# First layer's expert shares stored by blocks of 1024 tokens, second layer's routing done batch by batch inside the attention loop

## The edit

The first layer's store of the shares becomes one DMA for each block of 1024 tokens, issued when that block's shares are ready; the rows of ones are stored first. The stage ends when the ones and block 0 have landed; blocks 1 to 3 count on another semaphore, for which the expert stage waits before it loads the shares of its second block. In the second layer the routing stage is gone. The attention loop takes the steps of the routing of one batch into free places of its one shared PSUM bank (attention's result of batch b-1 is complete in batch b, its logits are formed there, and its shares in batch b+1), and the last batch's routing follows the loop. Exponentials replace the sigmoid. The router's weights are loaded with the attention's constants. The buffer of the weighed values is halved to make room. The first unit's weights, which the routing stage had loaded, are now loaded at the start of the expert stage, after an added clearing of the semaphores. The rest of the diff passes a flag `routed` through the steps.

```diff
-def store_shares(nc, keep, ctx, block, ident, comb, comb_ready, columns, send, sends):
-
-
-    combT = ctx.enter_context(nc.sbuf_tensor(keep.tag + "s_combT", [P, N], F32))
+def store_shares(nc, keep, ctx, block, ident, comb, comb_ready, columns, combT, ones_rows, repeats, share):
+
+
     ones = ctx.enter_context(nc.sbuf_tensor(keep.tag + "s_ones", [P, T], F32))
     ps = keep.ps
-    s = semaphores(nc, keep, keep.tag + "_store", "t_ready t_copied ones_set sent")
+    s = semaphores(nc, keep, keep.tag + "_store", "t_ready t_copied ones_set sent sent_later")
 
     @block.sync
     def _(sp):
-        sp.wait_ge(s.t_copied, B)
         sp.wait_ge(s.ones_set, 1)
-        for out, in_ in send(combT, ones):
-            sp.dma_start(out, in_).then_inc(s.sent, 16)
-        sp.wait_ge(s.sent, 16 * sends)
+        for b in range(B):
+            sp.dma_start(share[share.shape[0] - ones_rows:, b * T:b * T + T], ones[0:ones_rows, :]).then_inc(s.sent, 16)
+        for blk in range(NBLK):
+            tokens = slice(BLOCK * blk, BLOCK * blk + BLOCK)
+            sp.wait_ge(s.t_copied, STEPS * (blk + 1))
+            sp.dma_start(share[0:columns * repeats, tokens].rearrange("(e r) t -> e r t", r=repeats),
+                         combT[0:columns, tokens].unsqueeze(1).broadcast_to([columns, repeats, BLOCK]))\
+                .then_inc(s.sent_later if blk else s.sent, 16)
+        sp.wait_ge(s.sent, 16 * (B + 1))
 
     @block.tensor
     def _(pe):
@@ -717,9 +722,11 @@
             act.wait_ge(s.t_ready, i + 1)
             nc.scalar.copy(combT[0:columns, T * i:T * i + T], ps[0:columns, i % 2, :]).then_inc(s.t_copied, 1)
 
-    @block.vector
-    def _(dve):
-        nc.vector.memset(ones[:], 1.0).then_inc(s.ones_set, 1)
+    @block.gpsimd
+    def _(pool):
+        nc.gpsimd.memset(ones[:], 1.0).then_inc(s.ones_set, 1)
+
+    return s.sent_later, 16 * (NBLK - 1)
...
+                if first.ident_dram is None:
+                    sp.sem_inc(first.loaded, 16)
+                    sp.dma_start(first.raw[:], w_dram[0]).then_inc(first.loaded, 16)
                 load_first(0)
                 load(0, 0, 1, None)
                 load(0, 0, 2, None)
...
                         hold(sp, share_read, STEPS * (unit + 1), s.held)
+                        if later:
+                            sp.wait_ge(*later)
                         load_first(blk + 1)
...
+def attend_and_route(nc, keep, ident, router_dram, share_dram, columns, w_dram, wo_dram, rope_dram, ident_dram, mask_dram,
+                     spread_dram, parts_dram, peaks_dram):
 
...
-        weighed = sb("weighed", [P, 2, T])
+        weighed = sb("weighed", [P, T])
...
+            def store_share(r):
+                hold(sp, s.combT_copied, r + 1, s.held)
+                sp.dma_start(share_dram[:, ds(r * T, T)], vT[0:columns, :]).then_inc(s.share_stored, 16)
+
...
+            def route_T(r):
+                pe.wait_ge(s.xT_lo, 2 * r + 2)
+                for n, (a, x) in enumerate((a, x) for c in range(DC) for a, x in split_products(
+                        wrh[:, c, :], wrl[:, c, :], keep.xTh[:, c, ds(r * T, T)], keep.xTl[:, c, ds(r * T, T)])):
+                    last = nc.tensor.matmul(ps[0:columns, SHARED, :], a, x, start=n == 0, stop=n == 3 * DC - 1)
+                last.then_inc(s.lt_ready, 1)
+
+            def logits_back(r):
+                pe.wait_ge(s.lt_copied, r + 1)
+                for t in range(QT):
+                    last = nc.tensor.transpose(ps[:, SHARED, P * t:P * t + columns], vT[0:columns, P * t:P * t + P],
+                                               ident[0:columns, 0:columns])
+                last.then_inc(s.l_ready, 1)
+
+            def comb_T(r):
+                pe.wait_ge(s.comb_ready, r + 1)
+                for t in range(QT):
+                    last = nc.tensor.transpose(ps[0:columns, SHARED, P * t:P * t + P], comb[:, t, :], ident[:])
+                last.then_inc(s.combT_ready, 1)
+
+            def shared_bank(b, p, f, scored, last, more, routed):
...
+                    if f == 0 and routed:
+                        logits_back(b - 2)
+                    if f == 2 and routed:
+                        pe.wait_ge(s.l_copied, b - 1)
                     if f == 2 and last:
...
+                    if f == 10 and routed:
+                        if more:
+                            pe.wait_ge(s.proj_read, 4 * b + 8)
+                        else:
+                            pe.wait_ge(s.peaks_copied, group(b, 1 if scored else 0))
+                        comb_T(b - 2)
...
+                    if f == 10 and last:
+                        route_T(b - 1)
...
+                route_T(B - 1)
+                logits_back(B - 1)
+                pe.wait_ge(s.l_copied, B)
+                comb_T(B - 1)
...
             def copy_weighed(b, g):
                 act.wait_ge(s.av_ready, 3 * group(b, g) + 3)
-                wait(act, s.sums_moved, 16 * group(b, g))
-                act.wait_ge(packed[g % 2], 16 * (2 * b + g // 2 + 1))
-                nc.scalar.copy(weighed[:, g % 2, :], ps[:, 6, :]).then_inc(s.av_copied, 1)
-
-            def values(b, half):
+                act.wait_ge(s.sums_moved, 16 * (group(b, g) + 1))
+                act.wait_ge(packed[1 - g % 2], 16 * (2 * b + (g + 1) // 2 + 1))
...
+            def exponentials(r):
+                act.wait_ge(s.l_copied, r + 1)
+                nc.scalar.activation(gates[:], gates[:], ACT.Exp, scale=-1.0)
+                nc.scalar.activation(expd[:], shifted[:], ACT.Exp).then_inc(s.expd, 1)
+
...
+            def shift(r):
+                logits = ps[:, SHARED, :].rearrange("p (t e) -> p t e", t=QT)
+                dve.wait_ge(s.l_ready, r + 1)
+                link(r, 1, nc.vector.tensor_reduce(peak[:], logits[:, :, 0:E1], AX.X, ALU.max))
+                nc.vector.tensor_copy(gates[:], logits[:, :, E1:E1 + 2])
+                nc.vector.tensor_tensor(shifted[:], logits[:, :, 0:E1], wide(peak[:]), ALU.subtract).then_inc(s.l_copied, 1)
+
+            def shares(r):
+                hold(dve, s.expd, r + 1, s.held)
+                for t in range(QT):
+                    last = nc.vector.max(top8[:, t, :], expd[:, t, :])
+                link(r, 2, last)
+                for t in range(QT):
+                    last = nc.vector.match_replace(marked[:, t, :], top8[:, t, :], expd[:, t, :], -1.0)
+                link(r, 3, last)
+                link(r, 4, nc.vector.scalar_tensor_tensor(marked[:], marked[:], 0.0, expd[:], ALU.is_lt, ALU.mult))
+                link(r, 5, nc.vector.tensor_reduce(total[:], marked[:], AX.X, ALU.add))
+                link(r, 6, nc.vector.reciprocal(total[:], total[:]))
+                nc.vector.tensor_tensor(comb[:, :, 0:E1], marked[:], wide(total[:]), ALU.mult)
+                link(r, 7, nc.vector.tensor_scalar(gates[:], gates[:], 1.0, None, ALU.add))
+                nc.vector.reciprocal(comb[:, :, E1:E1 + 2], gates[:]).then_inc(s.comb_ready, 1)
+
+            def step(b, p, scored, weighed, last, more, routed):
                 for f in range(FILLS):
...
+                    if routed and p == 0 and f == 1:
+                        shift(b - 2)
+                    if routed and p == 0 and f == 9:
+                        shares(b - 2)
...
+                later = store_shares(nc, keep, ctx, block, first.ident, comb, comb_ready, E0, combT,
+                                     share.shape[0] - E0 * REPS0, REPS0, share)
+        expert_layer(nc, keep, UNITS0, False, ins["units0"], share_rows, None, first, later)
 
...
-        first = first_loads(nc, keep, outer, 3 * D, ins["ident"])
-        with ExitStack() as ctx:
-            logits = ctx.enter_context(nc.sbuf_tensor("logits1", [P, NT, columns], F32))
-            comb = ctx.enter_context(nc.sbuf_tensor("comb1", [P, NT, columns], F32))
-            with nc.Block() as block:
-                l_copied = route_logits(nc, keep, ctx, block, ins["router1"], ins["units1"][0], columns, logits, first)
-                comb_ready = share_softmax(nc, keep, ctx, block, logits, l_copied, comb)
-                store_shares(nc, keep, ctx, block, first.ident, comb, comb_ready, columns, send, 1)
+        ident = outer.enter_context(nc.sbuf_tensor("moe1_ident", [P, P], F32))
+        attend_and_route(nc, keep, ident, ins["router1"], share, columns, *keep.attention)
+        clear_semaphores(nc, keep)
+        first = First(raw=outer.enter_context(nc.sbuf_tensor("moe1_raw_first", [P, 3 * D], F32)), ident=ident,
+                      ident_dram=None, loaded=semaphores(nc, keep, keep.tag, "first_weights_loaded")[0])
         expert_layer(nc, keep, UNITS1, True, ins["units1"], share_rows, out, first)
```

More of the change, by code:

```diff
@@ L63, in __init__ @@
         self.tag = None
+        self.attention = None
 def semaphores(nc, keep, stage, names):
@@ L818, in share_groups, with expert_layer @@
     return [(s.ready, 1)]
[L821 to L871, removed]
```

(73 more changed lines are left out.)

51 lines of the change are left out of this document (38 added, 13 removed).

## The program it belongs to

```
# layer 0: 16 experts, top 2 of the best groups, plus one shared expert with share 1
out = shared + sum_e combine[:, e] * (silu(x @ w1[e]) @ w2[e])
# layer 1
x = layernorm(x + causal_attention(x))            # 16 heads of 16
probs = softmax(x @ router_w.T)                   # 64 experts
top_vals, top_idx = top_k(probs, 8); top_vals /= sum(top_vals)
comb = zeros.at[token, top_idx].add(top_vals)     # the shares
out = sum_e comb[:, e] * (silu(x @ g_e) * (x @ u_e)) @ d_e
      + sigmoid(x @ shared_gate) * shared(x)
```

## Where the time went without the edit

| | us |
|---|---|
| time, median of 3 runs | 2995.15 (2977.1 to 2999.16) |
| the profiled execution's own time | 2993.65 |
| its span | 2991.7 |
| busy: PE / DVE / ACT / POOL | 2542.2 (85%) / 1653.1 (55%) / 1214.3 (41%) / 632.6 (21%) |
| routing, layer 0 (from the last piece of attention's result to the first work of the experts) | 469.00 to 551.77 |
| attention 1 ends, experts 1 start | 1798.77, 1860.71 |

### Its profile

The page is one execution under the profiler, slowest core; times in us unless marked ns, Lnnn a source line. Parts: engine busy times, 40 slices in busy tenths (PEclk is TensorE's granted clock), DMA queues, the critical chain, the costliest instruction groups (busy, mean ns, idle before and its releaser), DMA issues. The chain is left out here.

```text
span 2991.7 us, 42936 instructions
## 1 busy us (share of the span) xinstructions
PE 2542.2 (85%) x11856; PEld 1892.6 (63%) x11856; DVE 1653.1 (55%) x3766; ACT 1214.3 (41%) x2402; POOL 632.6 (21%) x784
## 2 busy tenths in 40 slices
PE   7778774599999993877777764999999999999997
PEld 5555553487878782444444333888788878887886
DVE  5776764366666665766666533444454454445444
ACT  3443441254545551444444422433333333333332
POOL 1112110000000001333333210333233333333332
PEclk8889886799999996878777666999999999999999
DMA  2000000654545454444444301333343334333332
GB/s 108 8 14 7 7 0 14 122 147 116 145 116 144 111 133 111 107 116 113 108 107 107 88 24 57 111 115 112 97 124 113 110 93 129 111 115 100 113 110 76
DMA packets 116402, 281.25 MB, mean 94 GB/s; under 512 B 23131, under 2 KB 24411, under 8 KB 115419
## 3 DMA queue, kind: packets, MB, share of 16 engines
q1 hardware_dynamic: 116301, 280.14, 34.6%
HBM read 237.31 MB, written 34.11 MB: 91 GB/s over the span
## 5 line engine op out<-in xcount | busy, mean ns | idle before, releaser
L1246 POOL TENSOR_TENSOR moe1e_scaled<-moe1e_silu,moe1e_share 128x512 f32<-128x512 f32 x256 | 332.3, 1298 | 717.6 <-ACT moe1e_silu L1107 717.6
L1154 DVE TENSOR_TENSOR moe1e_act<-ps,moe1e_scaled 128x512 f32<-128x512 f32 x264 | 182.5, 691 | 494.6 <-POOL moe1e_scaled L1246 494.6
L1009 PE MATMUL ps<-xT_high,moe1e_guh 128*128 128x512 f32 (+1 forms) x1056 | 413.9, 392 | 17.4 <-DVE moe1e_gul L1141 16.1
L1009 PE MATMUL ps<-xT_low,moe1e_guh 128*128 128x512 f32 (+1 forms) x1056 | 412.1, 390 | 0.0
L1009 PE MATMUL ps<-xT_high,moe1e_gul 128*128 128x512 f32 (+1 forms) x1056 | 411.9, 390 | 0.0
L1123 ACT CAST moe1e_acth<-moe1e_act 128x512 fp32r<-128x512 f32 x264 | 164.1, 622 | 477.9 <-DVE moe1e_act L1154 477.9
L1773 DVE CUSTOM_DVE_ANT_0 ps<-ps,c_causal 128x384 f32<-128x384 f32 (+3 forms) x512 | 241.1, 514 | 178.5 <-PE ps L1482 166.4
L1680 ACT ACTIVATE c_probs<-ps 128x512 f32<-128x512 f32 (+1 forms) x384 | 192.1, 524 | 294.6 <-PE ps L1495 292.4
L1009 PEld LDWEIGHTS ps<-xT_high,moe1e_guh 128*128 128x128 f32 x1056 | 199.0, 188 | 63.0 <-issue 18.9
L1107 ACT ACTIVATE moe1e_silu<-ps 128x512 f32<-128x512 f32 x264 | 157.9, 598 | 193.8 <-PE ps L1009 193.8
L1164 DVE TENSOR_TENSOR moe1e_actl<-moe1e_act,moe1e_acth 128x512 fp32r<-128x512 f32 x264 | 181.8, 689 | 95.0 <-ACT moe1e_acth L1123 94.6
(11 more groups left out here) (252 smaller groups left out, 5079.6 us busy)
## 6 DMA issues: line engine op xcount, KB each, us to landing
moe1e_share<-share SPq DMA_DIRECT2D x256, 256.0 KB, 3.7
moe1e_raw<-in_units SPq DMA_DIRECT2D x128, 384.0 KB, 3.0
moe0e_share<-share SPq DMA_DIRECT2D x92, 512.0 KB
moe0e_raw<-in_units SPq DMA_DIRECT2D x92, 256.0 KB, 3.6
parts<-c_high SPq DMA_DIRECT2D x64, 256.0 KB, 3.3
c_q_stack<-parts SPq DMA_DIRECT2D x64, 192.0 KB, 3.5
c_k_stack<-parts SPq DMA_DIRECT2D x64, 192.0 KB, 4.5
parts<-c_low SPq DMA_DIRECT2D x32, 256.0 KB, 3.3
```

The source lines that it names most:

```text
L1009: last = nc.tensor.matmul(ps[:, 2 * h + part, :], a, x[:, c, ds(blk * BLOCK + h * T, T)], start=c == 0 and n == 0, stop=c == DC - 1 and n ...
L1154: nc.vector.tensor_tensor(act_all[:, k, h, :], ps[:, 2 * h + 1, :], scaled[:, h, :], ALU.mult)\
L1246: nc.gpsimd.tensor_tensor(scaled[:, h, :], silu[:, h, :], shares[:, T * h:T * h + T], ALU.mult)\
```

## A guess before measuring

Where the change acts, the kernel was taken as bound by chains running while other engines idle. Terms of -15, -40 and +23 us sum to -32 us, giving 2963 us, 8 times in 10 between 2935 and 2990.

## Timing with the edit

Run time stayed within half a per cent, down by 0.36%.

The changed kernel takes 2979.92 us (median of 20 runs, 2974.91 to 2986.33) against 2992.58 us before (20 runs): ratio 0.9964, 95% interval 0.9954 to 0.9974, so 0.4% faster.

The account below looks back on a forecast made before the run.

Parts of the forecast that it names:

- three terms: First layer -15 us, second layer's routing behind attention -40 us, routing moved into the attention loop +23 us; sum -32 us.
- First layer, forecast -15 us: Storing the first layer's shares by blocks gains 15 us, taken between 8 and 25 us.
- the expected moment: First layer's routing stage should end near 527 us, as a block of 0.72 MB takes about 8 us to store.
- the 8 us case: First layer: the load of the shares waits for all stores of blocks 1 to 3, so the gain is 8 us.
- The second layer's tail, forecast -40 us: Between second-layer attention and the experts' first cast, 22 of 61.9 us are left: gain 40 us.
- An eighth of the work: Second layer's tail: only the last batch's routing stays behind the loop, 7.9 us.
- the store: Second layer's tail: about 7.5 us for the store and the stage's end together.
- the first weights: Second layer's tail: at most 4.8 us of waiting for them, as the old router's start waited.
- the clearing: Second layer's tail: 2 us for the added clearing, a guess.
- The loop, forecast +23 us: Second layer's attention loop: seven batches' routing enters it, charged 3.3 us a batch, 23 us in all.
- The way given for a slower kernel: Attention loop: in-order engines delay each other at shared-bank hand-overs, 9 us a batch, losing 63 us; kernel about 3003 us.

## Looking back

### Why the prediction was wrong

The main cause of the measured outcome: the routing that was moved into the second layer's attention loop lengthened that stage by 44.7 us (650.6 to 695.3) and so took back the 43.4 us that its shorter tail gave. What is left is the first layer's gain. With that part alone the kernel took 2975.1 us against 2989.8 (ratio 0.9950), the whole change 2979.9 against 2992.6 (0.9964).

The forecast was a gain of 32 us, the measured one is 12.7. It had three terms, and their signs were right. As measured they come to -9.0 - 42.7 + 44.7 = -7.0 us. The two traces differ by 13.9; most of the rest, 5.3 us, lies ahead of everything that the change touches, in a stretch that differs by up to 6.7 us from one execution to the next.

- **First layer, forecast -15 us, measured -9.** The forecast named two cases: 8 us, if the load of the shares waits for the stores of blocks 1 to 3 issued ahead of it on the same queue, and 25 us, if it overtakes them; it took a value between. The stage ended near the expected moment, but the load then took 22.9 us in place of 7.6. So the 8 us case was the right one, and the term was too large because the middle was taken. The Trainium skill, page "DMA: Bandwidth & Descriptors", section "Queues, rings and completion order", says that each DMA engine takes the descriptors of a ring in their order; the trace agrees, as the last store landed at 540.0 and the load, issued at 522.1, was in at 545.0, with the DMA engines 0.9 busy from 509.7 on. No kernel was run with the load issued ahead of the stores.
- **The second layer's tail, forecast -40 us, measured -42.7.** An eighth of the work, the store, the first weights and the clearing came to 19.2 us against the 22 forecast. That the sum came out so near is partly luck: the last batch's routing took 11.9 us (1827.53 to 1839.39) and not 7.9, its store, the stage's end and the clearing together 3.5 (to 1842.85) and not 9.5, the first weights 3.9 and not 4.8.
- **The loop, forecast +23 us, measured +44.7.** This is the step that failed. It charged each batch for the amount of work (2.9 us of TensorE and a little more, 3.3 us a batch) and put the waits at the places where the work stands at nothing. The runs showed that these waits, and the lower clock behind them, were the larger part. With the same routing work in the loop, only ScalarE instead of VectorE emptying the logits' bank and the choice of the experts cut in seven pieces, the stage took 659.8 us, 9.2 above the kernel before, and the kernel 2949.3 us against 2984.0 (0.9865). So 35.5 of the 44.7 us went with the places, the same work being done. The 9.2 that are left are net of a clock that was better than in the kernel before (0.79 against 0.74). The stretch that holds the router's products and the transposes of the logits stayed 2.7 to 3.2 us a batch longer in every variant, about what was charged; the amount was not what failed.

The two places are these. The bank of the logits was emptied by VectorE at fill 1 of step 0, right behind the turn of its loop. There VectorE stands about 3 us, in both kernels. Before the change it cost TensorE 0.7 to 0.9 us; with the change TensorE needed the bank at once and waited 3.3 to 3.9 us. With VectorE's loop written out, the wait was 1.1 us in each batch, and the kernel took 2961.4 us against 2984.0 (0.9924); with ScalarE emptying the bank 2961.9 against 2989.8 (0.9912). And the choice of the experts kept VectorE from the row maxima for 4.8 us in one piece, each of its instructions waiting for the end of the one before; cut in seven, with row maxima between, the kernel took 2967.2 us against 2989.8 (0.9932).

A third thing, which the forecast left out, makes such a wait dearer: TensorE's clock. In the changed kernel the four transposes behind the wait take 1.01 us in the batches where it was 3.3 to 3.9 us, and 0.60 in the two where it was 1.1 and 0.9; with VectorE's loop written out they take 0.60 in all of them. The same 2818 matmuls of the stage kept TensorE busy 494.5 us in the changed kernel (granted clock 0.76) and 467.6 with the loop written out (0.80), though two executions of the old loop alone differ by 11.6 us in such a sum. The clock does not explain why the stage grew: in the kernel before it was 0.74, and those transposes take 1.01 us there in every batch. Of the growth 32.3 us are idle time of TensorE and 12.5 busy time. The two levels, 1.2 and 2.4 GHz, are seen in single matmuls of 512 columns, 0.63 and 0.39 us.

The way given for a slower kernel, that engines that work in order hold each other up at every hand-over of the shared bank at 9 us a batch, named the right mechanism at about two thirds of its size (44.7 us over seven batches is 6.4). The argument against it was only that TensorE had 20 of 80 us idle, which says nothing about who must wait at one moment. The halved buffer of the weighed values, a possible rival, is at most a small part: batch 1 has the single buffer and no choice yet, and its copies at steps 0, 1 and 2 come 11.98, 17.10 and 13.25 us behind the one ahead of them, against 11.66, 16.87 and 12.98 before. The kernel with both places mended has that single buffer too, and is 9.2 us above the kernel before.

### What to carry to other kernels

When work is moved into a loop of engines that exchange buffers, price it by what stands right ahead of each hand-over in the order of the engine that must give the buffer back, above all a loop's turn, and not by idle shares. Let the engine that comes to it first empty a shared bank, and cut a chain of dependent instructions into pieces between the work that others wait for. A wait that ends earlier only pays if what follows isn't queued behind the same transfers: here the stage ended 30 us earlier and the first product came 14 us earlier, 5 of which lay ahead of the change.

### What the runs showed of the hardware

- VectorE stands 2.8 to 3.5 us at the turn of a loop whose body is one batch, and a packet of 8 KB on an instruction queue falls into that time. With the choice left out of the body the pause is 0.2 us and no packet comes on that queue in 310 us of the loop, where the kernels with the pause have about five a batch; with the loop written out there is no pause. The Trainium skill, page "Runtime: NRT & Kernel Launch", section "Instruction fetch mechanics", says that a taken branch to instructions outside the window held fetches them first and stalls; the trace agrees, with the 3 us and the packet. Why the kernel before, whose body has no choice either, pauses 2.8 to 3.05 us and the one without the choice 0.2, stays open.
- Behind a wait of 3.3 to 3.9 us four transposes ran at the lower clock (1.01 us), behind one of 0.9 to 1.1 us at the upper (0.60). Over the stage of 695 us, the same matmuls were busy 26.9 us less in the kernel without the longer waits; up to 11.6 us of such a difference was seen between two executions of one loop.
- A load of 0.5 MB issued behind 2.2 MB of stores on one queue was in after 22.9 us, and after 7.6 with the stores landed.
- Stores from 16 partitions, in rows of 16 KB before and of 4 KB after, moved 96 and 93 GB/s with the DMA engines 0.91 and 0.86 busy, while a steady batch of the loop has 112 GB/s at 0.43.
